# Top-16 selection of a cross-attention as a GpSimd multiplication by the replaced scores, with the division behind the value matmuls and the passes written out

### Which function is being tuned?

```python
def _topk_cross_attn(h, ctx, w_q, b_q, w_kv, b_kv, w_co, b_co):
    ...
    scores = jnp.einsum('bqhd,bkhd->bhqk', q, k) / jnp.sqrt(jnp.float32(D))   # 16 heads of 8, 120 keys
    top_s, top_i = jax.lax.top_k(scores, TOPK)                                # TOPK = 16
    attn = jax.nn.softmax(top_s, axis=-1)
    vg = jnp.take_along_axis(v_bh[:, :, None, :, :], top_i[..., None], axis=3)
    o = jnp.einsum('bhqk,bhqkd->bqhd', attn, vg).reshape(B, L, C)
    return o @ w_co + b_co
```

### What does the change do?

GpSimd multiplies the exponentials by the replaced scores themselves: what was replaced is -2^80, so that the rest, times its score, is smaller by that factor. VectorE's selection is gone. The reciprocal of the sum is widened to one column per channel on GpSimd, times -2^-80, transposed on TensorE beside the output of the value matmuls, copied with it by ScalarE, and multiplied in on GpSimd. The value bias, which ScalarE added, is folded into the output bias during the set-up. The exponentials and the replaced scores have a buffer for each sequence, and the probabilities have no buffer of their own. The norm takes three small operations instead of four. Semaphore increments that nothing waited for are gone, and all passes are written out. The order of the groups within a pass moves with it.

```diff
-    GONE = -1.0e30
+    GONE = -2.0 ** 80
...
-        Sb = sb("Sb", L, NH, LC)
+        Sb = sb("Sb", L, 2, NH, LC)
...
-        E_ = sb("E_", L, NH, LC)
-        P = sb("P", L, 2, NH, LC)
+        E_ = sb("E_", L, 2, NH, LC)
...
-            for i in range(DEPTH):
-                body(i, range(i + 1))
-            with eng.Fori(DEPTH, PAIRS) as i:
-                body(i, range(DEPTH))
-            for i in range(PAIRS, PAIRS + DEPTH - 1):
-                body(i, range(i - PAIRS + 1, DEPTH))
+            for i in range(PAIRS + DEPTH - 1):
+                body(i, range(max(i - PAIRS + 1, 0), min(i + 1, DEPTH)))
...
@@ GpSimd @@
             def normalise(mv_ok, ln_ok, z_ok, x, mv, ln, z, eps, pair):
...
-                g.tensor_tensor(ln[:, 3, :], ln[:, 1, :], ln[:, 2, :], ALU.mult).then_inc(ln_ok, 1)
-                pool.wait_ge(ln_ok, after(pair, 4))
-                pool.sem_inc(passed, 1)
+                pool.wait_ge(ln_ok, after(pair, 3))
                 for b in range(2):
-                    g.tensor_scalar(z[:, b, :], x[:, b, :], ln[:, 2, b:b + 1], ln[:, 3, b:b + 1], ALU.mult, ALU.add) \
+                    g.tensor_scalar(z[:, b, :], x[:, b, :], ln[:, 1, b:b + 1], ln[:, 2, b:b + 1], ALU.add, ALU.mult) \
...
             def shift(pair, b, c):
-                if b == 0:
-                    pool.wait_ge(P_ok, after(pair - 1, 8, 4 + c + 1))
-                else:
-                    pool.wait_ge(P_ok, after(pair, 8, c + 1))
+                pool.wait_ge(pe_pcT, after(pair - 1, 8, 4 * b + c + 1))
...
-            def norm_top(pair, b, c):
+            def keep_top(pair, b, c):
                 h = 4 * c
+                pool.wait_ge(E_ok, after(pair, 8, 4 * b + c + 1))
+                pool.wait_ge(rep2_ok, after(pair, 2 * NH, b * NH + h + 4))
+                g.tensor_tensor(E_[:, b, h:h + 4, :], E_[:, b, h:h + 4, :], Sb[:, b, h:h + 4, :], ALU.mult) \
+                    .then_inc(P_ok, 1)
+
+            def widen(pair, b):
                 pool.wait_ge(rc_ok, after(pair, 2, b + 1))
-                pool.wait_ge(sel_ok, after(pair, 8, 4 * b + c + 1))
-                pool.wait_ge(pe_pcT, after(pair - 1, 8, 4 * b + c + 1))
-                g.tensor_tensor(P[:, b, h:h + 4, :], E_[:, h:h + 4, :],
-                                rc[:, h:h + 4, None].to_broadcast([L, 4, LC]), ALU.mult).then_inc(P_ok, 1)
+                if b == 0:
+                    pool.wait_ge(pe_o2, after(pair - 1, 2))
+                else:
+                    pool.wait_ge(pe_o2, after(pair, 2, 1))
+                g.tensor_scalar(rcw[:, :, :], rc[:, :, None].to_broadcast([L, NH, D]), 1.0 / GONE, None, ALU.mult) \
+                    .then_inc(rcw_ok, 1)
+
+            def divide(pair, b):
+                pool.wait_ge(ocu_ok, after(pair, 2, b + 1))
+                pool.wait_ge(pe_y2, after(pair - 1, 1))
+                g.tensor_tensor(ocT[:, b, :], ocu[:, b, 0, :], ocu[:, b, 1, :], ALU.mult).then_inc(ocT_ok, 1)
...
@@ GpSimd, order within a pass, as it stands after @@
+   keep_x1(i2); keep_top(i3, 1, 0); widen(i3, 0); columns of i1; shift(i3, 1, 1)
+   keep_top(i3, 1, 1); shift(i3, 1, 2); keep_top(i3, 1, 2); shift(i3, 1, 3); shift_top(i3, 1)
+   norm z2(i2); keep_top(i3, 1, 3); widen(i3, 1); divide(i3, 0); norm z1(i1)
+   shift(i2, 0, 0); divide(i3, 1); norm z0(i); shift(i2, 0, 1); keep_top(i2, 0, 0); norm z3(i3)
+   keep_top(i2, 0, 1); shift(i2, 0, 2); keep_top(i2, 0, 2); shift(i2, 0, 3)
+   swiglu(i3, 0); swiglu(i3, 1); shift_top(i2, 0); swiglu(i3, 2); swiglu(i3, 3)
+   keep_top(i2, 0, 3); shift(i2, 1, 0)
...
@@ VectorE @@
-            def select(pair, b, c):
-                h = 4 * c
-                dve.wait_ge(rep2_ok, after(pair, 2 * NH, b * NH + h + 4))
-                dve.wait_ge(E_ok, after(pair, 8, 4 * b + c + 1))
-                v.scalar_tensor_tensor(E_[:, h:h + 4, :], Sb[:, h:h + 4, :], GONE / 2, E_[:, h:h + 4, :],
-                                       ALU.is_lt, ALU.mult).then_inc(sel_ok, 1)
...
@@ ScalarE @@
             def oc_copy(j, b):
                 act.wait_ge(pe_o2, after(j, 2, b + 1))
-                a.activation(ocT[:, b, :], bank(OC_BANK[b], C, 0, L), ACT.Identity, bias=col("b_kv", 1)) \
-                    .then_inc(ocT_ok, 1)
+                act.wait_ge(ocT_ok, after(j - 1, 2, b + 1))
+                a.copy(ocu[:, b, :, :], two(bank(OC_BANK[b], C, 0, 2 * L))).then_inc(ocu_ok, 1)
...
@@ TensorE, cross_values @@
-                r.then_inc(pe_o2, 1)
+                pe.wait_ge(rcw_ok, after(j, 2, b + 1))
+                back_to(bank(OC_BANK[b], C, L, 2 * L), rcw[:, :, :].rearrange("p h d -> p (h d)")).then_inc(pe_o2, 1)
```

More of the change, by code:

```diff
@@ L85, in pixart_layers_kernel @@
         modb = sb("modb", C, NM - NBK, 2)
-        bso = sb("bso", C, 1)
+        bso, bco = sb("bso", C, 1), sb("bco", C, 1)
         x0 = sb("x0", L, 2, C)
         c0 = sb("c0", LC, 2, C)
-        st0, mv0, ln0 = sb("st0", L, 2, 6), sb("mv0", L, 2, 2), sb("ln0", L, 4, 2)
+        st0, mv0, ln0 = sb("st0", L, 2, 6), sb("mv0", L, 2, 2), sb("ln0", L, 3, 2)
         z0 = sb("z0", L, 2, C)
@@ L113, in pixart_layers_kernel @@
         zb = sb("zb", L, 2, C)
-        t0, t1, t2, dl = sb("t0", L, 2, C), sb("t1", L, 2, C), sb("t2", L, 2, C), sb("dl", L, 2, C)
+        t0, t2, dl = sb("t0", L, 2, C), sb("t2", L, 2, C), sb("dl", L, 2, C)
         x1 = sb("x1", L, 2, C)
-        st1, mv1, ln1 = sb("st1", L, 2, 6), sb("mv1", L, 2, 2), sb("ln1", L, 4, 2)
+        st1, mv1, ln1 = sb("st1", L, 2, 6), sb("mv1", L, 2, 2), sb("ln1", L, 3, 2)
         z1 = sb("z1", L, 2, C)
@@ L131, in pixart_layers_kernel @@
         xA, xM, xB = sb("xA", L, 2, C), sb("xM", L, 2, C), sb("xB", L, 2, C)
-        st2, mv2, ln2 = sb("st2", L, 2, 6), sb("mv2", L, 2, 2), sb("ln2", L, 4, 2)
+        st2, mv2, ln2 = sb("st2", L, 2, 6), sb("mv2", L, 2, 2), sb("ln2", L, 3, 2)
         z2 = sb("z2", L, 2, C)
@@ L143, in pixart_layers_kernel @@
         lc, rc = sb("lc", L, NH), sb("rc", L, NH)
-        E_ = sb("E_", L, NH, LC)
-        P = sb("P", L, 2, NH, LC)
-        ew2 = E_[:, 0:7, :].rearrange("p h k -> p (h k)")[:, 0:6 * C].rearrange("p (k n) -> p k n", n=C)
-        ew2T = E_[:, 8:15, :].rearrange("p h k -> p (h k)")[:, 0:6 * C].rearrange("p (k n) -> p k n", n=C)
-        wada = P[:, 0, 0:10, :].rearrange("p h k -> p (h k)")[:, 0:9 * C].rearrange("p (k n) -> p k n", n=C)
+        E_ = sb("E_", L, 2, NH, LC)
+        ew2 = E_[:, 0, 0:7, :].rearrange("p h k -> p (h k)")[:, 0:6 * C].rearrange("p (k n) -> p k n", n=C)
+        ew2T = E_[:, 0, 8:15, :].rearrange("p h k -> p (h k)")[:, 0:6 * C].rearrange("p (k n) -> p k n", n=C)
+        wada = E_[:, 1, 0:10, :].rearrange("p h k -> p (h k)")[:, 0:9 * C].rearrange("p (k n) -> p k n", n=C)
         vbdc = sb("vbdc", LC, 2 * NG, 4, 32)
         pcT = sb("pcT", LC, NH, L)
+        ocu = sb("ocu", C, 2, 2, L)
         ocT = sb("ocT", C, 2, L)
+        rcw = sb("rcw", L, NH, D)
         y2T = sb("y2T", C, 2, L)
         x3 = sb("x3", L, 2, C)
-        st3, mv3, ln3 = sb("st3", L, 2, 6), sb("mv3", L, 2, 2), sb("ln3", L, 4, 2)
+        st3, mv3, ln3 = sb("st3", L, 2, 6), sb("mv3", L, 2, 2), sb("ln3", L, 3, 2)
         z3 = sb("z3", L, 2, C)
@@ L227, in pixart_layers_kernel @@
         u_ok, m1_ok, d1_ok = sems("u_ok m1_ok d1_ok")
-        sel_ok, = sems("sel_ok")
+        ocu_ok, rcw_ok = sems("ocu_ok rcw_ok")
         max1_ok, rep1_ok, max2_ok, rep2_ok = sems("max1_ok rep1_ok max2_ok rep2_ok")
@@ L240, in pixart_layers_kernel @@
         id0, id_ok, zero_ok = one("id0"), one("id_ok"), one("zero_ok")
-        passed = one("passed")
         w_rows, w_ln, w_qkv0, w_fold = one("w_rows"), one("w_ln"), one("w_qkv0"), one("w_fold")
@@ L253, in pixart_layers_kernel, with iterations @@
         DEPTH = 4
-        def iterations(eng, body):
-            for i in range(DEPTH):
-                body(i, range(i + 1))
-            with eng.Fori(DEPTH, PAIRS) as i:
-                body(i, range(DEPTH))
-            for i in range(PAIRS, PAIRS + DEPTH - 1):
-                body(i, range(i - PAIRS + 1, DEPTH))
+        def iterations(body):
+            for i in range(PAIRS + DEPTH - 1):
+                body(i, range(max(i - PAIRS + 1, 0), min(i + 1, DEPTH)))
         S1_BANK = [3, 4, 5, 3]
@@ L402, in body @@
                     store(i3)
-            iterations(sp, body)
+            iterations(body)
             sp.wait_ge(x4_out, after(PAIRS - 1, 32))
@@ L440, in normalise @@
                 pool.wait_ge(mv_ok, after(pair, 1))
-                pool.sem_inc(passed, 1)
                 g.tensor_scalar(ln[:, 0, :], mv[:, :, 1], eps, None, ALU.add).then_inc(ln_ok, 1)
                 g.tensor_tensor(ln[:, 1, :], mv[:, :, 0], minus[0:L, :], ALU.mult).then_inc(ln_ok, 1)
-                pool.wait_ge(ln_ok, after(pair, 4, 1))
+                pool.wait_ge(ln_ok, after(pair, 3, 1))
                 g.tensor_tensor(ln[:, 2, :], ln[:, 0, :], mhalf[0:L, :], ALU.pow).then_inc(ln_ok, 1)
-                pool.wait_ge(ln_ok, after(pair, 4, 3))
```

(101 more changed lines are left out.)

7 lines of the change are left out of this document (removed).

### Where does the old version spend its time?

How to read it: one execution, slowest core, us unless ns; L and a number is a source line. 1 busy time by engine, 2 the same in 40 slices (tenths; PEclk the granted TensorE clock), 3 DMA queues, 4 the chain that set the end, 5 groups by cost and what they waited for, 6 DMA issues and landing times. The chain is left out here.

```text
span 530.3 us, 13345 instructions
## 1 busy us (share of the span) xinstructions
PE 422.0 (80%) x3497; PEld 294.5 (56%) x3497; DVE 408.0 (77%) x2038; ACT 339.2 (64%) x798; POOL 260.7 (49%) x436
## 2 busy tenths in 40 slices
PE   2995498869899889888988889879998895666345
PEld 1783275537666766476656656665676554434234
DVE  3222154999899989798989898998999899498900
ACT  1252264747689768777877779767887683566333
POOL 5403013353748384637572767357546563537422
PEclk9996798989999999999999999999999997898568
DMA  8200001000100110011001000101010001000000
GB/s 220 103 1 22 11 18 29 9 21 24 30 10 23 32 30 11 22 30 29 8 22 31 11 25 21 34 1 33 21 36 11 7 21 36 20 2 21 0 2 10
DMA packets 21417, 13.88 MB, mean 26 GB/s; under 512 B 6228, under 2 KB 20874, under 8 KB 21354
## 3 DMA queue, kind: packets, MB, share of 16 engines
q1 hardware_dynamic: 18754, 9.81, 7.2%
q0 software_dynamic: 592, 2.03, 1.2%
q10 hardware_dynamic: 2008, 1.38, 1.0%
HBM read 6.06 MB, written 1.05 MB: 13 GB/s over the span
## 5 line engine op out<-in xcount | busy, mean ns | idle before, releaser
L479 POOL TENSOR_TENSOR E_<-S,top 128x480 f32<-128x480 f32 x64 | 63.8, 1002 | 75.0 <-DVE top L644 74.7
L498 POOL TENSOR_TENSOR P<-E_,rc 128x480 f32<-128x480 f32 x64 | 66.8, 1059 | 20.2 <-DVE E_ L663 13.2
L644 DVE MAX8 top<-S 128x8 f32<-128x120 f32 x256 | 53.4, 271 | 16.7 <-ACT S L962 16.4
L656 DVE MATCH_REPLACE8 Sb<-top,S 128x120 f32<-128x120 f32 x256 | 65.6, 268 | 0.0
L648 DVE MATCH_REPLACE8 S<-top,S 128x120 f32<-128x120 f32 x256 | 65.5, 267 | 0.0
L1223 PE MATMUL ps<-kbdc,qcT 128*128 128x480 f32 x128 | 61.2, 589 | 0.7 <-ACT qcT L1065 0.7
L652 DVE MAX8 top<-S 128x8 f32<-128x120 f32 x256 | 53.1, 270 | 0.0
L1226 PE MATMUL ps<-ident,P 128*120 128x128 f32 x256 | 42.0, 297 | 11.8 <-POOL P L498 11.3
L1226 PEld LDWEIGHTS ps<-ident,P 128*120 128x120 f32 x256 | 31.9, 149 | 27.3 <-issue 15.9
L1223 PE MATMUL ps<-kbd,q1T 128*64 128x512 f32 x128 | 35.6, 662 | 12.0 <-issue 11.9
L469 POOL TENSOR_TENSOR u<-u,sa 128x256 f32<-128x256 f32 x32 | 24.9, 779 | 40.2 <-ACT u L954 36.9
(11 more groups left out here) (207 smaller groups left out, 1045.8 us busy)
## 6 DMA issues: line engine op xcount, KB each, us to landing
kbd<-k1T SPq DMA_DIRECT2D x128, 8.0 KB
kbdc<-kcT SPq DMA_DIRECT2D x128, 7.5 KB
ew<-in_L_xcond_e_w ACTq DMA_DIRECT2D x1, 1152.0 KB
xM<-xA SPq DMA_DIRECT2D x8, 128.0 KB, 2.1
xB<-xM SPq DMA_DIRECT2D x8, 128.0 KB
c<-in_ctx SPq DMA_DIRECT2D x8, 120.0 KB, 2.1
vcM<-vcA SPq DMA_DIRECT2D x8, 120.0 KB, 2.8
vcB<-vcM SPq DMA_DIRECT2D x8, 120.0 KB, 2.5
```

Of the source, the lines that this page charges most:

```text
L479: g.tensor_tensor(E_[:, h:h + 4, :], S[:, b, h:h + 4, :], top[:, b, h:h + 4, 0:1].to_broadcast([L, 4, LC]), ALU.subtract) \
L498: g.tensor_tensor(P[:, b, h:h + 4, :], E_[:, h:h + 4, :], rc[:, h:h + 4, None].to_broadcast([L, 4, LC]), ALU.mult).then_inc(P_ok, 1)
L644: v.max(top[:, b, h, 0:8], S[:, b, h, :]).then_inc(max1_ok, 1)
L656: v.match_replace(Sb[:, h, :], top[:, b, h, 8:16], S1[:, h % 4, :], GONE).then_inc(rep2_ok, 1)
```

### How long did it take before?

| | us |
|---|---|
| median of 3 runs | 534.13 |
| lowest and highest | 533.85, 535.26 |
| the profiled execution | 532.33 |
| its span in the profile | 530.3 |
| TensorE busy with matmuls | 422.0 (80%) |
| VectorE busy | 408.0 (77%) |
| ScalarE busy | 339.2 (64%) |
| GpSimd busy | 260.7 (49%) |

### What did the forecast say?

VectorE was taken to set the 55 us pass, then TensorE's 48.8 us plus 2.5 to 3 us of gaps: 51.5 us. Seven passes' 24 us off 534, with the end about even, gave 510 us, between 498 and 525.

### What happened to the run time?

Change in run time: -3.6%.

The kernel after takes 514.45 us (median of 4 runs, 513.55 to 516.27) against 533.99 us before: 0.964 of the time, 95% interval 0.960 to 0.968, so 19.5 us less. The profiled execution's span is 513.4 us, before it was 530.3.

A forecast was written before the change was run, and what follows sets the result against it.

The forecast's parts named there:

- Seven passes' worth of dense work gives 24 us: Steady passes over one pair: each falls from 55 to 51.5 us, 3.5 us less, giving 24 us over seven passes.
- Up to 1.7 us each: Ahead of a pass's first operation: writing passes out removes VectorE's stop, 5.0 us in three passes, inside the loop.
- VectorE sets the pace: Steady pass of 55 us: VectorE, busy for 50 us, paces it; alone it would allow about 48 us after the change.
- TensorE has 48.8 us of work and keeps 2.5 to 3 us of gaps, so 51.5 us a pass: Pass after the change: TensorE's 48.2 us plus 0.6 for two transposes, with part of its 6.8 us of gaps staying.
- GpSimd has room, so its additions are free: GpSimd, busy 31.4 us a pass, gains four 128x128 operations of some 0.3 to 0.5 us, loses four tiny ones.
- The way to the other side: GpSimd's fixed order holds a norm back: Norm delayed behind a multiplication with unready scores: 4.5 us in each of eight passes, giving 542 us; slower 0.08.
- The last 45 us come out about even: Kernel's end, waiting on latency, VectorE busy 17.6 us: selection leaves the chain, division enters it, about even.

### Why the time came out inside the range, and which steps were wrong

The change made the kernel 19.5 us faster (533.99 to 514.45 us); 510 us was forecast, in a range of 498 to 525. The direction and the size held, but the sum was put together wrongly.

**The main cause.** About half of the gain is the loop. With the passes written out and nothing else changed, the old kernel took 522.8 us, 10.0 less than the kernel before in the same comparison (532.8 us). The rest came from the end of the program: with the loop gone in both, the stretch behind the last of VectorE's reciprocals of 128x256, of which each pair has one, shrank from 85.0 us to 77.2. It holds the rest of the tenth pass, in which two pairs are left, and the eleventh, with the last pair alone. Almost nothing came from the full passes, 51.8 to 52.2 us long with the selection on VectorE and 52.1 us without, since GpSimd's new order gave back most of what VectorE had saved. In the old order, leaving the selection out shortened a pass from 52 to 50.1 us and the whole from 522.8 to 504.7 us. In the new order one small operation of GpSimd, the normalisation of the prototype weights (128x240, 0.58 us), waited 2.5 us behind two of 1.2 and 1.0 us, and TensorE waited 1.6 us for it. Moving it ahead of them brought 50.6 us a pass and 505.0 us in all, so it accounts for 1.5 of the 2 us a pass; the other 0.5 us were not taken apart.

That the time came out 4.5 us from the forecast is in part luck: the 24 us were put on seven passes, of which those without a branch gave almost nothing. What made up for it were the branches, about 10 us in all, and the last one and a half passes, 7.8 us shorter.

**"Seven passes' worth of dense work gives 24 us", each 3.5 us shorter than 55.** This is the step that failed. The 55 us had been read from two stretches inside the loop and were taken for every pass. Only three distances between passes were 55 us, those with a branch back; the other full ones had always been 52. Three branches of some 3 us come to 9 us, close to the 10.0 that writing out alone measured; full passes had no 24 us to give.

**"Up to 1.7 us each" for VectorE's stop ahead of a pass.** Mis-sized: 5.0 us were divided by three passes, but the 165 us looked at held only two such stops, of some 2.5 us each; the one ahead of them was 2.66 us. With the loop written out, a pass got 2.7 to 3.2 us shorter. The Trainium skill, Advanced Engine Details and Errata, Control Flow Timing, gives about 108 ns for a compare-and-branch. The trace shows far more for going back around this loop, up to 2.66 us of VectorE's time, and the measurement decides. What fills that time was not tested.

**VectorE sets the pace.** Right in part. With the passes written out in the old order it was busy for 49.8 of 52.1 us, but taking 5.4 us of work from it shortened a pass by 1.8 us only. After the change it was busy for 45.5 of 52.1 us and still part of the chain, since putting the eight operations back cost 2.6 to 5.0 us a pass, 4.0 in the mean.

**TensorE has 48.8 us of work and keeps 2.5 to 3 us of gaps, so 51.5 us a pass.** Close (52.1 us) for a wrong reason. TensorE was busy for 47.3 to 47.9 us and kept 4 to 5 us of gaps, 1.6 of them for GpSimd's late normalisation. The same busy time, 47.6 us, went into 50.1 us in the old order without the selection, with 2.5 us of gaps.

**GpSimd has room, so its additions are free.** Right on the sum and wrong on the order. It was busy for 32.6 us of a pass. The widening took 0.56 us and the multiplication behind the values 0.45, against an estimate of 0.3 to 0.5; the wide multiplication took 1.20 us, where the one by a broadcast reciprocal had taken 1.06 in the mean and 0.99 in the median. The Trainium skill, GPSIMD Engine Reference, Elementwise — side-by-side cycle accounting, says that the two operands of such an operation share one read port, at some 2.6 cycles an element. No run here tells that from another reason why two full operands cost more than one full and one broadcast. With all that the division added left out, the pass stayed at 52.0 us, still with the 1.6 us of TensorE's wait for the normalisation of the prototype weights.

**The way to the other side: GpSimd's fixed order holds a norm back.** The mechanism did happen, but to the normalisation of the prototype weights and not to one of the norms: it stood behind a multiplication that waited for ScalarE's exponentials, and cost 1.5 us a pass in place of the 4.5 that it was priced at. The forecast held it against the time as a risk and had nothing of it in the sum.

**The last 45 us come out about even.** Off by some 2 us. From VectorE's first MAX8 of the last pass to the end, the kernel before took 42.8 us, the old order with the passes written out 44.0, and the kernel after 40.6. So of the 7.8 us gained behind the last reciprocal of 128x256 between the latter two, 3.4 lie in the last pass and 4.4 in the partly filled one ahead of it. Leaving the selection out in the old order gave 5.7 us of such a gain, and putting its eight operations back in the new order took 5.5 away. The division that entered the chain cost nothing that shows (77.2 us with it, 77.7 without). The other 2 us weren't taken apart.

**What stays open.** Why VectorE's eight operations cost 4.0 us a pass in the new order and 1.8 us in the old one is only partly explained. In the new order their durations add up to 7.3 us a pass and not 5.4, as some ran beside operations of GpSimd, whose own work grew from 32.6 to 35.0 us; TensorE's wait for the late normalisation of the prototype weights grew from 1.6 to 2.9 us; and TensorE's mean clock fell to 0.94 or 0.97 in four of five passes. In the fifth it stayed at 1.00, and there they cost 2.6 us.

### What carries over to other kernels?

Measure the length of every pass by one operation that recurs in each, before a pass is multiplied by their number: those inside a loop and those outside may differ, and here that difference was about half of the gain. When work moves off the busiest engine, look at the first small operation behind the moved ones in the order of the engine that takes them, and at when its input is ready; an engine that is 60% busy can still hold up the others by its order alone. What an engine's work is worth is the pass with and without it, in the same order, and not its busy time: eight operations of VectorE, 5.4 us, were worth 1.8 us a pass in one order and 4.0 in the other.

### What did the runs show of the hardware?

- Going back in a loop of the hardware left VectorE idle for 2.5 to 2.7 us, with nothing to wait for. It cost 2.7 to 3.2 us a pass in the old kernel. With the new kernel put into a loop again it cost 3.3 us where TensorE's clock stayed at 1.00, and 4.7 and 4.8 us in two passes with a mean clock of 0.97.
- TensorE's granted clock fell behind short gaps. With the loop put back, TensorE was busy for 2.37 of 4 us, and its mean clock was 0.69 in that stretch and 0.88 in the next; with the selection put back it was busy for 2.37 of 4.08 us, and the clock was 0.78 and 0.80 in the next two. So a part of these stretches ran at 1.2 GHz. In the kernel before, the stop at the branch left the clock of the pass at 1.00. In the passes with a mean clock of 0.94 to 0.97, TensorE's busy time for about the same 432 instructions was 49 to 50.7 us, against some 47.6 in the kernel after.
- Operations of VectorE and GpSimd that ran side by side made each other longer. VectorE's selection of 128x480 took 0.65 us in the median and up to 1.44 us, and up to 1.69 us where it was put back. With its eight a pass gone, the same 52 operations of GpSimd took 29.7 us in place of 31.2; with them put back into the new kernel, 35.0 in place of 32.6.
- A GpSimd operation on 128x480 took 0.99 us for a subtraction and, in the median, 0.99 us for a multiplication, both with a broadcast operand, and 1.20 us for a multiplication of two full tiles.
